# First two x pairs and projection weights loaded as float32 and cast on chip, in a layer of causal attention and a Hadamard-transformed FFN

### What does this kernel compute?

```python
# attention, B, L, H = 4, 4096, 2048, rank 256
state, action = x @ Ws, x @ Wa
q = einsum('bir,bjr->bij', state, action) / 16
out = einsum('bij,bjh->bih', softmax(where(causal, q, -inf)), x)
x1 = layernorm(x + out @ Wo.T + bo)
# FFN
hidden = fwht(silu(x1 @ W1.T) * (x1 @ W3.T))
y = layernorm(x1 + hidden @ W2.T)
```

### What does the change do?

Pairs 0 and 1 of x are loaded as float32 into `x32` by SyncE's queue in eight quarters, and the weights as float32 into `w32` by ScalarE's queue in four. VectorE casts the quarters of x to `xs`, ScalarE those of the weights to `wsa`. The float32 tiles lie where x tiles 16 to 31 come later, so GpSimd waits for all casts before it issues pair 8; it issues its first pair, now pair 2, when the second quarter of the weights has landed.

```diff
+        SX = ExitStack()
+        sb(SX, "xs_lo", [128, 16, 2048], BF16)
+        x32 = [sb(SX, f"x32_{i}", [128, 2, 2048], F32) for i in range(2)]
+        w32 = sb(SX, "w32", [128, 16, 512], F32)
+        SX.close()
         xs = sb(SA, "xs", [128, 32, 2048], BF16)
...
# TensorE
                 if h == 0:
-                    t.wait_ge(s_wsa[g], 16)
+                    t.wait_ge(s_wsa, g + 1)
...
-                if h == 0:
-                    t.wait_ge(s_x0[g], 16)
+                if h < 2:
+                    t.wait_ge(s_xc, G + 1)
                 elif g == 0:
                     t.wait_ge(s_x[h], 32)
...
# VectorE
+            def x_cast(h, c):
+                v.wait_ge(s_x32[h][c], 16)
+                v.tensor_copy(xs[:, 2 * h:2 * h + 2, c * 512:(c + 1) * 512],
+                              x32[h][:, :, c * 512:(c + 1) * 512]).then_inc(s_xc, 1)
+
+            x_cast(0, 0)
+            x_cast(0, 1)
             for h in range(16):
                 x_copy(h, 0)
+                if h == 0:
+                    x_cast(0, 2)
+                    x_cast(0, 3)
+                    x_cast(1, 0)
                 if h >= 1:
                     proj_out(h - 1)
                 if h in (3, 4):
                     score(h - 3, 0)
                 x_copy(h, 2)
+                if h == 0:
+                    for c in range(1, 4):
+                        x_cast(1, c)
...
# ScalarE
+            def w_cast(c):
+                s.wait_ge(s_w32[c], 16)
+                s.activation((wsa0[:], wsa1[:], wsa2[:, 0:4, :], wsa2[:, 4:8, :])[c],
+                             w32[:, 4 * c:4 * c + 4, :], AF.Copy).then_inc(s_wsa, 1)
+
+            for c in range(4):
+                s.dma_start(out=w32[:, 4 * c:4 * c + 4, :],
+                            in_=d_wsa[:, 4 * c:4 * c + 4, :]).then_inc(s_w32[c], 16)
+            w_cast(0)
             for h in range(16):
                 x_copy(h, 1)
+                if h == 0:
+                    for c in range(1, 4):
+                        w_cast(c)
                 if h in (3, 4):
                     expo(h - 3)
                 x_copy(h, 3)
...
# GpSimd
-            for c in range(4):
-                g.dma_start(out=xs[:, 0:2, c * 512:(c + 1) * 512],
-                            in_=d_xk[0:256, c * 512:(c + 1) * 512].rearrange("(t p) d -> p t d", p=128)
-                            ).then_inc(s_x0[c], 16)
-                g.dma_start(out=(wsa0[:], wsa1[:], wsa2[:, 0:4, :], wsa2[:, 4:8, :])[c],
-                            in_=d_wsa[:, 4 * c:4 * c + 4, :]).then_inc(s_wsa[c], 16)
             g.dma_start(out=mask_bf[:], in_=d_mask).then_inc(s_mask, 16)
-            for h in range(1, 16):
+            g.wait_ge(s_w32[1], 16)
+            for h in range(2, 16):
+                if h == 8:
+                    g.wait_ge(s_xc, 8)
+                    g.wait_ge(s_wsa, 4)
                 for tt in range(2):
...
# SyncE
+            for h in range(2):
+                for c in range(4):
+                    sp.dma_start(out=x32[h][:, :, c * 512:(c + 1) * 512],
+                                 in_=d_xk[256 * h:256 * (h + 1), c * 512:(c + 1) * 512].rearrange(
+                                     "(t p) d -> p t d", p=128)).then_inc(s_x32[h][c], 16)
```

More of the change, by code:

```diff
@@ L252, in build_nc @@
         s_mask = sem("s_mask")
-        s_wsa = [sem(f"s_wsa{i}") for i in range(4)]
-        s_x0 = [sem(f"s_x0{i}") for i in range(4)]
+        s_wsa = sem("s_wsa")
+        s_xc = sem("s_xc")
+        s_x32 = [[sem(f"s_x32{h}{i}") for i in range(4)] for h in range(2)]
+        s_w32 = [sem(f"s_w32{i}") for i in range(4)]
         s_x = [sem(f"s_x{i}") for i in range(16)]
```

### What does the profiler show before the change?

The page is one execution under the profiler, slowest core; times in us unless marked ns, Lnnn a source line. Parts: engine busy times, 40 slices in busy tenths (PEclk is TensorE's granted clock), DMA queues, the critical chain, the costliest instruction groups (busy, mean ns, idle before and its releaser), DMA issues.

```text
span 3161.3 us, 51816 instructions; the slowest of 8 cores (3139.8 to 3161.3 us)
## 1 busy us (share of the span) xinstructions
PE 3053.0 (97%) x20144; PEld 1906.4 (60%) x20144; DVE 1807.0 (57%) x2718; ACT 800.4 (25%) x1179; POOL 166.6 (5%) x306
## 2 busy tenths in 40 slices
PE   6999999999999999999999999999989999999998
PEld 6878874444444444444444444444458888888887
DVE  2352225667656665576656765576655565655745
ACT  1221101223333333332333333333321020100201
POOL 2000000000000000000000000000010010010000
PEclk9999999999999999999999999999999999999999
DMA  9510468874554455544554455544576686888965
GB/s 148 99 45 18 73 119 241 244 221 93 114 115 92 93 120 114 108 85 97 116 123 90 91 114 114 114 87 100 117 233 210 222 285 206 287 238 243 294 214 174
DMA packets 154095, 467.00 MB, mean 148 GB/s; under 512 B 11392, under 2 KB 94464, under 8 KB 118784
## 3 DMA queue, kind: packets, MB, share of 16 engines
q0 software_dynamic: 36832, 186.83, 32.6%
q1 hardware_dynamic: 116016, 271.61, 25.5%
q10 hardware_dynamic: 1008, 5.24, 0.5%
HBM read 482.67 MB, written 109.05 MB: 187 GB/s over the span
## 4 chain that ended last, share of the span: by engine, by line
PE 88%; DMA 6%; DVE 2%; issue 1%; ACT 1%; POOL 0%; DVEq 0%; SPq 0%; ACTq 0%; POOLq 0%
PE bA L491 28%; PE dp L639 21%; PE bC L491 14%; PE bB L491 7%; PE av L429 6%; PE zp L471 5%; DMA wr<-w2p 2%; PE tw L505 2%; DMA y1d<-zb 1%; DMA wotA<-wot 1%; PE sc L394 1%; DMA xs<-xk 1%; PE av L359 1%; PE tp L381 1%; PE pja L359 1%
## 5 line engine op out<-in xcount | busy, mean ns | idle before, releaser
L491 PE MATMUL bA<-yr,wraw 128*128 128x512 f16 x2048 | 483.8, 379 | 0.2 <-ACT snap L1191 0.2
L639 PE MATMUL dp<-wr,ar 128*128 128x256 bf16 x3072 | 422.4, 275 | 21.4 <-DVE as L904 16.3
L1191 ACT ACTIVATE snap<-bA 128x512 f32<-128x512 f32 x384 | 229.2, 597 | 821.7 <-PE bA L491 815.4
L491 PEld LDWEIGHTS bA<-yr,wraw 128*128 128x128 bf16 x2048 | 200.2, 98 | 240.0 <-issue 0.7
L639 PEld LDWEIGHTS dp<-wr,ar 128*128 128x128 bf16 x3072 | 301.9, 98 | 60.4 <-issue 23.9
L639 PE MATMUL dp<-wt,as 128*128 128x256 bf16 x2048 | 309.3, 275 | 0.0
L429 PE MATMUL av<-pt,xs 128*128 128x256 bf16 x2048 | 244.7, 275 | 11.3 <-ACT pt L1107 9.2
L886 DVE TENSOR_TENSOR wt<-wr 128x1024 bf16<-128x1024 bf16 x128 | 88.1, 689 | 277.8 <-DMA wr<-w2p 155.2
L491 PE MATMUL bB<-yr,wraw 128*128 128x512 f16 x1024 | 241.9, 379 | 0.0
L948 DVE TENSOR_TENSOR snap<-snap,bC 128x512 f32<-128x512 f32 x128 | 87.7, 685 | 252.2 <-PE bC L491 251.7
L1232 ACT ACTIVATE pp<-dp 128x512 f32<-128x512 f32 x95 | 56.7, 597 | 666.6 <-PE dp L639 663.5
(11 more groups left out here) (167 smaller groups left out, 4112.1 us busy)
## 6 DMA issues: line engine op xcount, KB each, us to landing
wr<-w2p SPq DMA_DIRECT2D x124, 1024.0 KB, 6.8
wraw<-w1tp POOLq DMA_DIRECT2D x32, 1024.0 KB, 8.8
wraw<-w3tp POOLq DMA_DIRECT2D x32, 1024.0 KB, 11.1
trx<-w2ch POOLq DMA_DIRECT2D x32, 1024.0 KB, 11.1
hid<-hst SPq DMA_DIRECT2D x64, 512.0 KB, 7.4
w2p<-tr SPq DMA_DIRECT2D x32, 1024.0 KB, 17.7
ar<-hid SPq DMA_DIRECT2D x48, 512.0 KB, 8.6
zb<-bo POOLq DMA_DIRECT2D x16, 1024.0 KB, 10.4
```

Source lines behind the costliest of these rows:

```text
L491: mm = t.matmul(bank[:], wk(k), yk(k), start=(first and k == 0), stop=(last and k == 7), skip_group_check=True)
L639: mm = t.matmul(bank[bk][:, col:col + 256], lhs, rhs, start=(kg == 0 and c == 0 and col == 0), stop=(kg == 7 and c == 3), skip_group_check ...
L1191: s.activation(snap[q % 2][:, idx, :], bank[:], AF.Copy).then_inc(s_snap, 1)
```

### How long did it take before?

| | |
|---|---|
| median of 3 executions | 3169.16 us (3166.26 to 3490.28) |
| the profiled execution | 3162.92 us, span of its slowest core 3161.3 us |
| spans of the 8 cores | 3139.8 to 3161.3 us, granted TensorE clock 0.989 to 0.993 |
| TensorE busy | 3053.0 us, 97% of the span |
| VectorE, ScalarE, GpSimd busy | 57%, 25%, 5% |
| DMA | 467.00 MB, mean 148 GB/s |
| chain that ended last | TensorE 88%, DMA 6%, VectorE 2% |

### Faster or slower?

The kernel now needs 1.1% more time.

The change makes the kernel slower: 3195.28 and 3200.77 us against 3163.95 to 3169.16 us, ratio 1.0109 with a 95% interval of 1.0087 to 1.013, about 34 us by the ratio and 32 by the medians of these runs. (Each side also had executions in which one die ran at a lower granted clock; they are left out of the ratio.) The prediction was 3166 us, range 3157 to 3174.

What follows compares the result with a forecast made beforehand. Bound by the DMA hand-over to TensorE at 37.4 us: 8.4 MB from near 3 us, slowed by GpSimd, land near 33; 2 to 3 us of cast and copy give 35 against 38, gaining about 3: 3166 us, range 3157 to 3174.

Steps and rivals of the forecast that it cites:

- The diff acts on the first 40 us alone: Kernel start: TensorE waits for loads until pair 1 lands at 37.40 us; from then on it never waits.
- the hand-over from DMA to TensorE: Start of the kernel: the moment, now 37.4 us, when TensorE stops waiting for loads; only an earlier one moves the end.
- A float32 load costs the DMA engines about what the casting load did: Early loads: 363 GB/s read on the casting queue, 337 on the other; 8.4 MB at 300 to 337 take 25 to 28 us.
- GpSimd's loads share the engines with the rest: From near 15 us, GpSimd's loads of pair 2 on slow the remaining 4 MB to two thirds rate, landing near 33.
- The last quarter of the weights: End of the early loads: needs ScalarE's cast and xT copy, 2 to 3 us, before TensorE runs on at 35.
- The way to the other side: Early loads: GpSimd exceeds its third, casts precede copies; last quarter lands near 40, TensorE starts at 43, total 3174 us.
- The prediction's gain of 3 us: Whole kernel: TensorE runs on at 35 us against 38 before, later pairs hidden by TensorE; about 3 us gained.

### Why was the prediction wrong?

The main cause of the 34 us: the first two pairs of x were moved to a queue of their own in rows of 2 KB, and the DMA engines served it about one row for each 8 KB row of the weights, and then one for each row of GpSimd's later tiles, 8 KB read and 4 KB written. x got 60 GB/s of full engines, and pair 1, the last thing TensorE needs before it can run without a stop, was there at 74.1 us instead of 37.4. With x loaded in 8 KB rows instead it was there at 35.8 us, although GpSimd's tiles were still let go at half of the weights (5 us later, as these landed later), and the ratio to before fell from 1.0109 to 1.0007 (0.9989 to 1.0025). With the early ones of GpSimd's tiles cut to 2 KB read and 1 KB written in a row, and x left as it was, pair 1 was there at 45.4 us and the ratio was 1.0044 (1.001 to 1.0079).

- *The diff acts on the first 40 us alone, and what moves the hand-over from DMA to TensorE moves the end one for one.* Right in the second part; the stretch itself grew to 75 us. The landing of pair 1 moved by 36.7 us, the end of the projection stage by 35.3, the whole by about 34. TensorE's busy time stayed (3051.4 us after, 3053.0 before).
- *A float32 load costs the DMA engines about what the casting load did.* Right for rows of 8 KB: 421 ns each for the weights from 4 to 9 us, against 403 ns for GpSimd's from 42 to 72. For 2 KB rows it is dearer by the byte, 134 to 144 ns each; but with x alone in the engines they still gave 261 GB/s, where the prediction counted on 300 to 337. That is no cause of 34 us.
- *GpSimd's loads share the engines with the rest: about 4 MB remain, and at two thirds of the rate they land near 33 us.* This is the step that failed: pair 1 landed at 74.1 us. It split the engines' time evenly among the queues. They are served row for row, and the rows were of unequal length: from 42 to 72 us 876 of GpSimd's rows carried 3.59 MB as written and 884 of x 1.81 MB, and x had 26.6% of the engines' time. The error begins before GpSimd starts: from 4 to 9 us the weights moved 1.08 MB and x 0.30 MB. So when GpSimd's tiles were let go, at 14.7 us, not 4 but 5.1 MB remained, 3.4 of them x, and at 60 GB/s those take 57 us. When the weights were in, at 27.1 us, two thirds of x were still to come. With GpSimd held back until x had landed, the last quarter came at 34.3 us. A smaller slip is in the sum itself: half of the 8.4 MB at 300 to 337 GB/s ends at 15.5 to 17 us, and the other half at two thirds of that rate at 34 to 38, not 33.
- *The last quarter of the weights is what TensorE waits for at the end.* Wrong with it: the weights, in long rows, were all in SBUF at 27.1 us and the last of them being cast at 29.0, and TensorE waited for x. With the weights' part of the change alone the stage ended 4 us earlier than before and the ratio was 0.998 (0.9948 to 1.0013).
- *The way to the other side: GpSimd takes more than its third and the landing slips to 40 us, 3174 us in all.* The direction was seen and the size was not, for want of a price. The row lengths in the diff, 2 KB against 8 KB, gave it: a quarter of the rival's bytes as read for each row. That casts stand ahead of the copies was seen too: in VectorE's program the next cast stands ahead of the copies, and between its casts at 22.5 and 33.1 us it copied to `xT` only once. The last quarter of x sets the end either way.

The prediction's gain of 3 us was not found when GpSimd was held back either: x landed 3 us ahead of the old time, but pair 2 was asked for later and reached TensorE at 46.1 us on the slowest core, after a wait of 3.8 us, and the ratio was 1.0 (0.9988 to 1.0013).

### What carries over to other kernels?

When loads are spread over several queues, compare the length of their rows and not only their bytes: in these runs, while all had work, each moved about one row for each row of the others, so the queue with the short rows got the small share. Give the transfers that are needed first rows at least as long as those of the rest, or hold back what is not needed yet; here, splitting the urgent tiles by columns for an early start made them land last. In a profile, equal packet counts beside unequal megabytes are the sign, in a stretch in which both queues have work from end to end.

### What did the runs show of the hardware?

- A queue's share of the bytes follows its row length, over rows of 1 to 8 KB. Packets, with the small ones that close a transfer: 312 to 311 (weights in 8 KB rows and x in 2 KB rows), 987 to 945 (GpSimd's 8 KB rows and x in 2 KB rows), 179 to 178 (weights and x, both in 8 KB rows), 1320 to 1319 (GpSimd's rows of 2 KB read and 1 KB written, and x in 2 KB rows). The closest to an exception is the earliest stretch, 4 to 9 us, with 132 rows of weights to 145 of x.
- A 2 KB row of a load took 134 to 144 ns of an engine beside 8 KB ones, 120 ns alone (95.5% of 160 us over 1274) and 114 ns beside others that were 2 KB as read.
- Small transfers suffer too: GpSimd's load of the 32 KB identity, 2.3 us to landing before, took 11.4 us after, and on four cores TensorE's first transposes waited 12 to 13 us for it. Here that cost next to nothing: the first quarter of x landed at 12.0 us and the second only at 22.4.
- The Trainium skill, "DMA: Bandwidth & Descriptors", section "Rules for kernel authors", says that spreading loads over SyncE, ScalarE and GpSimd brings no bandwidth, since they run on the same engines. The runs agree: from 20 to 30 us the DMA share was 1.03 before and 1.02 after. What the spreading changed was which transfer lands first.
